# Sorted-token experts: the seven overflow tiles' weight loads issued over four turns of SyncE's loop in place of one

## The diff under test

Before, turn g = 4 of SyncE's loop issues the weights of all seven overflow tiles between its token load and its store. After, turn 3 issues those of overflow tiles 0 and 1, turn 4 those of 2 and 3, turn 5 those of 4 and 5, turn 6 that of tile 6; turn 2 issues none, as its range holds negative numbers only. The wait for `experts_ready` moves to turn 3. The transfers, their number and their sizes stay as they are.

```diff
             for g in range(2, groups):
                 load_tokens(g)
-                if g == 4:
+                if g == 3:
                     sp.wait_ge(S["experts_ready"], 1)
-                    for i in range(extra1):
+                for i in range(2 * (g - 3), min(2 * (g - 2), extra1)):
+                    if i >= 0:
                         sp.wait_ge(S["down_done"], i + 1)
                         load_expert(slots_early[i], of_tile(i), extra_loaded[i])
                 store_outputs((g - 2) * XS_GROUP, (g - 1) * XS_GROUP)
```

## The computation

```python
x = hidden_states.reshape(-1, h)                       # 1024 x 128
shared_out = _swiglu(x, shared_gate_w, shared_up_w, shared_down_w)
logits = x @ gate_w
topk_ids = jnp.argmax(logits, axis=-1)
scores = jax.nn.sigmoid(jnp.max(logits, axis=-1))[:, None]
xs = x * scores
order = jnp.argsort(topk_ids)
sorted_x = xs[order]
g = _grouped_mm(sorted_x, routed_gate_w, tokens_per_expert)   # 32 x 128 x 256
u = _grouped_mm(sorted_x, routed_up_w, tokens_per_expert)
d = _grouped_mm(jax.nn.silu(g) * u, routed_down_w, tokens_per_expert)
out = shared_out + d[inv]
```

## The kernel as it stood

| what | value |
|---|---|
| median of 3 runs | 1811.47 us (1809.13 to 1811.84) |
| profiled execution, its own time | 1811.99 us |
| its span in the trace | 1810.2 us |
| TensorE busy over the span | 1693.2 us (94%) |
| stretch 1725 to 1735 us: TensorE busy, granted clock | 10.00 of 10.00 us, 1.00 |
| stretch 1745 to 1755 us: TensorE busy, granted clock | 2.85 of 10.00 us, 0.84 |
| stretch 1755 to 1765 us: TensorE busy, granted clock | 6.20 of 10.00 us, 0.64 |
| stretch 1765 to 1775 us: TensorE busy, granted clock | 10.00 of 10.00 us, 1.00 |

### Profiler output for the unedited kernel

One profiled execution on the slowest core, in us unless ns is written; L12 is line 12 of the kernel. 1 busy time (PEld: TensorE's weight loads), 2 busy tenths in 40 slices (PEclk: granted clock), 3 DMA queues, 4 the chain that ended last, 5 costly groups with the idle time before them and its releaser, 6 DMA issues.

```text
span 1810.2 us, 27143 instructions
## 1 busy us (share of the span) xinstructions
PE 1693.2 (94%) x9704; PEld 713.8 (39%) x9705; DVE 1285.2 (71%) x1754; ACT 1128.6 (62%) x2271; POOL 65.5 (4%) x267
## 2 busy tenths in 40 slices
PE   4799999999999999999999999999699899998575
PEld 2422222222222222222222222422577577777475
DVE  5978888888888888888888888772366656664522
ACT  3467777777777777777777777678233455554132
POOL 1000000000000000000000000000000000000101
PEclk8899999999999999999999999999599899998788
DMA  3141120210201202102022020003011500004042
GB/s 110 29 44 16 15 25 5 28 21 9 25 13 20 25 4 27 18 13 25 8 24 25 5 26 6 3 1 130 15 39 39 152 1 1 1 1 140 24 114 73
DMA packets 65576, 58.83 MB, mean 32 GB/s; under 512 B 13209, under 2 KB 61801, under 8 KB 63833
## 3 DMA queue, kind: packets, MB, share of 16 engines
q1 hardware_dynamic: 63779, 55.67, 15.8%
q0 software_dynamic: 512, 1.05, 0.2%
q10 hardware_dynamic: 1152, 0.39, 0.2%
HBM read 31.22 MB, written 6.30 MB: 21 GB/s over the span
## 4 chain that ended last, share of the span: by engine, by line
PE 84%; issue 6%; DVE 4%; ACT 2%; DMA 1%; POOL 1%; SPq 0%; POOLq 0%; ACTq 0%; DVEq 0%
PE ps L736 23%; PE ps L729 21%; PE ps L655 19%; PE ps L896 5%; PE ps L877 5%; PE ps L839 3%; PE ps L816 3%; PE ps L885 2%; ACT probs L1124 1%; DVE step_max L1321 1%; PE ps L671 1%; PE ps L606 1%; POOL xs_sorted L589 0%; PE ps L758 0%; DVE xn L1267 0%
## 5 line engine op out<-in xcount | busy, mean ns | idle before, releaser
L1321 DVE TENSOR_REDUCE step_max<-ps 128x2 f32<-128x1024 f32 (+1 forms) x832 | 963.2, 1200 | 212.9 <-PE ps L655 212.8
L1124 ACT ACTIVATE probs<-ps 128x512 f32<-128x512 f32 x1632 | 842.4, 606 | 285.0 <-PE ps L729 284.9
L655 PE MATMUL ps<-kbufs,qbufs 75*128 75x512 bf16 (+1 forms) x1664 | 493.1, 378 | 17.0 <-DVE step_max L1321 10.6
L729 PE MATMUL ps<-qbufs,kbufs 78*128 78x512 bf16 x1632 | 499.8, 383 | 3.3 <-ACT probs L1124 1.4
L736 PE MATMUL ps<-probs,v 128*9 128x512 f32 x3264 | 436.1, 596 | 0.0
L729 PEld LDWEIGHTS ps<-qbufs,kbufs 78*128 78x128 bf16 x1632 | 124.1, 97 | 534.2 <-ACT probs L1124 424.8
L655 PEld LDWEIGHTS ps<-kbufs,qbufs 75*128 75x128 bf16 x1664 | 162.0, 98 | 175.2 <-issue 18.4
L1456 DVE COPY probs<-ps 128x512 f32<-128x512 f32 (+1 forms) x104 | 69.8, 671 | 85.1 <-PE ps L885 85.1
L736 PEld LDWEIGHTS ps<-probs,v 128*9 128x9 f32 x3264 | 49.5, 88 | 168.5 <-ACT probs L1124 143.6
L1179 ACT COPY k_parts<-ps 128x512 f32<-128x512 f32 (+1 forms) x104 | 59.1, 569 | 82.9 <-PE ps L877 82.7
L896 PE MATMUL ps<-kbufs,probs 128*128 128x128 f32 (+1 forms) x816 | 109.0, 277 | 0.1
(11 more groups left out here) (251 smaller groups left out, 768.1 us busy)
## 6 DMA issues: line engine op xcount, KB each, us to landing
kbufs<-k_parts SPq DMA_DIRECT2D x45, 306.0 KB
kbufs<-in_L_ffn_We_dram SPq DMA_DIRECT2D x62, 64.0 KB, 1.9
xs_sorted<-zeros SPq DMA_DIRECT2D x1, 2496.0 KB, 17.2
kbufs<-in_ctx_dram SPq DMA_DIRECT2D x2, 1152.0 KB
qbufs<-q_parts SPq DMA_DIRECT2D x96, 24.0 KB
k_parts<-xs_sorted SPq DMA_DIRECT2D x9, 256.0 KB, 3.1
kbufs<-in_ctx_dram SPq DMA_DIRECT2D x2, 1024.0 KB, 10.0
v<-L_ffn_routed_gate_w_dram SPq DMA_DIRECT2D x16, 128.0 KB, 2.5
```

Of the source, the lines that this page charges most:

```text
L655: last = pe.matmul(ps[:, 3 + t, 0:w], qbuf[n % 3][0:ROW_SHIFT, t * P:(t + 1) * P], kbuf[h % 3][0:ROW_SHIFT, s * BANK:s * BANK + w], start= ...
L729: pe.matmul(ps[:, bank_of(place), :], kbuf[(n // 2) % 3][0:ROWS, t * P:(t + 1) * P], qbuf[n % 3][0:ROWS, :], start=True, stop=True).then_i ...
L1124: act.activation(probs[:, u % SLOTS, :], ps[:, bank_of(place), :], ACT.Exp, scale=SCALE)\
L1321: dve.tensor_reduce(step_max[:, n % 2, 2 * pair:2 * pair + 2, s], ps[:, 3 + 2 * pair:5 + 2 * pair, 0:w], AX.X, ALU.max)\
```

## Timing with the edit

| | before | after |
|---|---|---|
| median of 5 runs | 1811.47 us (1806.06 to 1811.84) | 1798.72 us (1793.14 to 1801.33) |
| profiled execution, its own time | 1811.99 us | 1801.33 us |
| its span in the trace | 1810.2 us | 1799.6 us |
| loop: first transpose of tile 0 to the last down product | 71.92 us | 59.20 us |

The account below looks back on a forecast made before the run. TensorE was taken to pace the tile loop until SyncE's weight issues held back its tokens. From 1811.6 us, 12.74 us saved less 0.5 us for a late token load, 12.2 us, gave 1799.2 us, between 1796.5 and 1803.5.

Parts of the forecast that it names:

- What bounds the loop: Tile loop: TensorE sets the pace until tokens run out; SyncE's 21 weight issues delay a token load, 10.95 us idle.
- SyncE can keep up with two tiles a turn: Spread turns of SyncE's loop: two tiles' weights, a store and a token load take about 5.4 us, under 5.8 us.
- The sum: Tile 22 in the loop transposed 12.74 us earlier: about 11.1 of missing tokens, 1.6 of two slower tiles.
- The term that was off: First spread turn: token load out about 1 us later, margin for tile 16 about nil, so 0.5 us taken off.
- The way to no gain: Loop's four spread turns: late token loads cost 12.8 us in all, time stays at 1811.6 us; within 0.2% given 0.05.

## Looking back

### Why the prediction was right

The main cause: one instruction stream issued the token loads and the overflow weights in program order, and seven tiles' weights in a row (21 issues, 15.4 us) held back the token load that TensorE needed next. TensorE stood idle for 10.95 us and then ran its next two tiles at a granted clock of 0.50 for most of their time. Spread over four turns, the weights let a token load out each 5.4 to 6.3 us, TensorE waits for no tokens behind the first group, and its loop over the 39 tiles takes 59.20 us instead of 71.92.

- *What bounds the loop.* The prediction said that the stop came from the order of issue on SyncE. Two runs show it. With an eighth of the bytes in the same 21 issues the kernel took 1808.85 us, as before (1808.70 us, measured along with it). With the full burst left in place, but the token loads issued by ScalarE, it took 1796.56 us, 12.1 us less, which is the change's gain without the change.
- *SyncE can keep up with two tiles a turn.* The prediction put 5.4 us of issuing (two tiles' weights 4.4, a token load and a store 0.5 each) against the 5.8 us in which TensorE works off a group of four tiles. Token loads went out 6.29, 5.35, 5.94 and 5.64 us apart, and none was waited for. So it held, but with less to spare than the sum says: 0.8 to 1.5 us that pass in each of these turns between the token load and the first weight were not in it, and the first three turns that issue weights together took 17.58 us against TensorE's 17.4. The limit is real: with four and three tiles in two turns the kernel took 1803.48 us, with a stop of 4.0 us behind the four.
- *The sum.* 12.74 us was forecast for the stop and the slow restart, and the loop became 12.72 us shorter; the medians differ by 12.75 us. The agreement within the loop is the mechanism's; that of the medians to a few hundredths is luck, since their interval runs from 8 to 17 us and the kernel before had a median of 1808.70 us in later runs. The transfers were not removed and cost nothing where they went: with the DMA engines busy at 0.76 and 0.83 in the two 10 us stretches where they now lie, TensorE was busy for all of both.
- *The term that was off.* 0.5 us was set aside for a late token load in the first spread turn, from an issue 1 us later than the cadence. It went out 0.5 us late, since two tiles took 3.8 us rather than 4.4 (0.36 us of that, because the mean of seven had held one issue of 1.63 us), and its tokens, which landed 3.5 us after the issue and were used 4.08 us after it, were there in time. That term should have been nil. It is within the spread of the runs.
- *The way to no gain.* The prediction named token loads that land late behind the weights in all four turns. None landed too late for TensorE.

Loading fewer weights, without register reads, was not tried; so how the 2.06 us of a tile divides between them and the three issues is known only from the traces (0.34 to 0.38 us for each issue, just under 0.8 us ahead of the first).

### What to carry to other kernels

An issuing engine that waits for nothing can still be the bottleneck: look at the timeline of its queue, and count issues, not bytes, between two transfers that a compute engine needs. Transfers that aren't urgent should be cut into portions that fit, with the urgent load and the store, into the time in which the compute engine uses up one group, or the urgent loads should go to another engine's queue; here both gave the same (0.9931 and 0.9930 of the time before). A stop of the matmul engine costs more than its idle time, so price it from one unit of work before it to the first that is again at full pace behind it.

### What the runs showed of the hardware

The price of a restart was not expected to vary as it did. Busy times by stretch, with the granted clock third from the end; first the kernel before, the idle stretch and two behind it:

```profile
1748.00:1758.80 10.80, 0.00 (x0) 0.00 (x1) 0.48 (x2) 0.00 (x0) 0.00 (x0) 0.68 0.78 222
1758.80:1762.00 3.20, 3.20 (x15) 3.20 (x16) 0.54 (x2) 0.65 (x2) 0.00 (x0) 0.50 0.24 70
1762.00:1768.00 6.00, 6.00 (x55) 6.00 (x54) 2.18 (x8) 2.61 (x9) 0.00 (x0) 0.99 0.02 4
```

and the kernel with the weights of four tiles issued in one turn and of three in the next:

```profile
1741.50:1745.70 4.20, 0.22 (x2) 0.03 (x1) 0.62 (x2) 0.19 (x1) 0.00 (x0) 0.88 0.68 198
1745.70:1751.30 5.60, 5.58 (x26) 5.58 (x27) 0.88 (x3) 1.30 (x4) 0.00 (x0) 0.50 0.70 216
1751.30:1758.00 6.70, 6.70 (x61) 6.70 (x60) 3.02 (x10) 2.87 (x9) 0.00 (x0) 0.98 0.51 144
```

After 10.95 us of idling TensorE worked at 0.50, its level of 1.2 GHz, for about 3.2 us, and lost 1.63 us against its 1.45 us cadence; after 4.0 us of idling it worked at 0.50 for about 5.6 us and lost 2.81 us. The kernel before with an eighth of the weights' bytes lost 2.61 us after 9.24 us. So in these three traces, one of each kernel, the longer stop was not the dearer restart. The Trainium skill, on the page "TensorE: Matmul & The Clock Gate", Part 1, says that the array falls from 2.4 to 1.2 GHz when it idles, and that the point of the change differs from run to run. The rows agree on the first. On the second the three traces say little, as each is of another kernel; nearer to it is the start of the loop, which is the same in all five kernels and follows a wait of 3.9 us in each: from the first transpose of tile 0 to that of tile 5 it took 5.86 and 5.87 us in two traces, at a mean granted clock of 0.71, and 6.25 to 6.31 us in three, at 0.61. The short stop of 4.0 us cost 7.0 us in all.
